# One fp32 pass for every product, and transposes one tile ahead in the feed-forward part

**Trace summary.** How to read it: one execution, slowest core, us unless ns; L and a number is a source line. 1 busy time by engine, 2 the same in 40 slices (tenths; PEclk the granted TensorE clock), 3 DMA queues, 4 the chain that set the end, 5 groups by cost and what they waited for, 6 DMA issues and landing times.

```text
span 657.4 us, 16799 instructions
## 1 busy us (share of the span) xinstructions
PE 617.6 (94%) x4860; PEld 521.8 (79%) x4860; DVE 472.1 (72%) x2315; ACT 502.3 (76%) x1610; POOL 305.4 (46%) x350
## 2 busy tenths in 40 slices
PE   1878999999999999999999999999998999999996
PEld 1656787888878878888887878878777999999995
DVE  5468778757766775776776687666657888888884
ACT  3276867877786787777779678668787999999994
POOL 1133335244343343334343342545336877878773
PEclk9998999999999999999999999999999999999999
DMA  7144201000000100100010010003000000000010
GB/s 200 36 125 167 80 7 46 8 5 27 22 0 15 38 0 5 33 16 4 17 33 0 5 37 12 6 19 105 2 1 8 25 31 24 24 32 24 24 34 32
DMA packets 23601, 21.87 MB, mean 33 GB/s; under 512 B 4928, under 2 KB 22800, under 8 KB 23568
## 3 DMA queue, kind: packets, MB, share of 16 engines
q1 hardware_dynamic: 21664, 18.85, 9.4%
q10 hardware_dynamic: 1904, 2.62, 1.4%
HBM read 10.23 MB, written 4.19 MB: 22 GB/s over the span
## 4 chain that ended last, share of the span: by engine, by line
PE 54%; ACT 21%; DVE 13%; issue 10%; DVEq 1%; DMA 1%; POOL 0%; ACTq 0%
ACT probs L645 15%; PE ps_job L1106 7%; PE ps_job L1108 6%; PE ps_job L1107 6%; PE ps_o L1241 5%; PE ps_o L1242 5%; PE ps_y L1155 4%; PE ps_z L1241 4%; PE ps_z L1242 4%; PE ps_th L1252 4%; PE ps_pt L1136 4%; PE ps_score L1125 4%; DVE xn L910 3%; ACT y_hi L667 2%; DVE probs L870 1%
## 5 line engine op out<-in xcount | busy, mean ns | idle before, releaser
L645 ACT ACTIVATE probs<-probs,neg_max 120x128 f32<-120x128 f32 (+3 forms) x544 | 207.0, 383 | 114.6 <-DVE neg_max L870 114.4
L547 POOL TENSOR_TENSOR probs<-probs,row_rec 120x512 f32<-120x512 f32 (+1 forms) x144 | 134.5, 955 | 279.0 <-DVE row_rec L881 279.0
L645 ACT ACTIVATION_READ_ACCUMULATOR probs<-probs,neg_max 120x1 f32 (+2 forms) x544 | 102.9, 189 | 0.0
L870 DVE CUSTOM_DVE_ANT_0 probs<-ps_score,mask_block 120x128 f32<-120x128 f32 (+1 forms) x416 | 92.5, 281 | 6.5 <-issue 6.3
L574 POOL TENSOR_TENSOR q<-w_raw,gain 128x1024 f32<-128x1024 f32 x32 | 77.3, 2414 | 38.9 <-ACT w_raw L705 38.9
L1155 PE MATMUL ps_y<-pt,v_all 128*64 128x240 f32 (+3 forms) x576 | 71.3, 368 | 12.0 <-ACT pt L657 5.8
L1106 PE MATMUL ps_job<-wo_hi,y_hi 128*128 128x256 f32 x256 | 78.2, 306 | 0.3 <-DVE x_all L847 0.3
L1125 PE MATMUL ps_score<-kb,q 64*120 64x128 f32 (+3 forms) x1088 | 77.6, 281 | 0.8 <-DVE neg_max L870 0.5
L1125 PEld LDWEIGHTS ps_score<-kb,q 64*120 64x120 f32 (+2 forms) x1088 | 64.3, 180 | 15.9 <-issue 9.7
L1108 PE MATMUL ps_job<-wo_hi,y_lo 128*128 128x256 f32 x256 | 72.3, 282 | 0.0
L1107 PE MATMUL ps_job<-wo_lo,y_hi 128*128 128x256 f32 x256 | 72.2, 282 | 0.0
(11 more groups left out here) (144 smaller groups left out, 1488.6 us busy)
## 6 DMA issues: line engine op xcount, KB each, us to landing
x_all<-in_L_attn_X_dram SPq DMA_DIRECT2D x8, 512.0 KB, 3.6
out_dram<-pt SPq DMA_DIRECT2D x32, 128.0 KB, 1.7
w_raw<-in_L_ffn_w_dram SPq DMA_DIRECT2D x2, 1024.0 KB, 5.9
v_all<-v_st SPq DMA_DIRECT2D x16, 112.0 KB
st_wq<-in_L_attn_Wq_dram ACTq DMA_DIRECT2D x1, 1024.0 KB, 8.3
st_wo<-in_L_attn_Wo_dram ACTq DMA_DIRECT2D x4, 256.0 KB, 10.5
v_all<-v_st SPq DMA_DIRECT2D x16, 64.0 KB
v_all<-v_all SPq DMA_DIRECT2D x56, 4.0 KB
```

The lines of the kernel that those rows point to most:

```text
L547: pool.tensor_tensor(p, p, row_rec[0:un.rows, un.slot, 0:2 * un.groups].unsqueeze(2) .to_broadcast([un.rows, 2 * un.groups, un.keys]), ALU ...
L645: last = act.activation(p, p, ACT.Exp, scale=-1.0, bias=neg_max[0:un.rows, un.slot, 2 * r + g:2 * r + g + 1], accum_out=row_sum[0:un.rows, ...
L870: last = dve.tensor_tensor_reduce(probs[0:un.rows, u // 2 % 3, un.slot, group, 0:un.keys], ps_score[g][0:un.rows, col:col + un.keys], mask ...
```

**Starting point.**

| | before |
|---|---|
| time, median of 3 | 659.45 us |
| profiled execution, its time / its span | 659.23 us / 657.4 us |
| PE busy | 617.6 us (94%) |
| ACT busy | 502.3 us (76%) |
| DVE busy | 472.1 us (72%) |
| POOL busy | 305.4 us (46%) |
| first projection product starts at | 19.11 us |
| first scores of batch 0 / of batch 5 | 29.54 us / 311.81 us |
| transposes of two tiles in a row start at | 559.74 us / 564.60 us |

**Task.**

```python
# attention: window of 64 keys and 4 sink keys, causal
h = (x - mean(x)) / sqrt(var(x) + 1e-5)
Q, K, V = h @ Wq, h @ Wk, h @ Wv          # 256 -> 1024, 256, 256
P = softmax(mask(Q K^T / 8))              # 4 query heads share a key head
x = x + (P V) @ Wo                        # 1024 -> 256
# feed-forward: weights quantised to -1, 0, 1 times a scale
h = layer_norm((x - mean(x)) / sqrt(var(x) + 1e-5), ln1_g, ln1_b)
h = gelu(h @ ternary(w1).T + b1)          # 256 -> 1024
h = layer_norm(h, ln2_g, ln2_b)
x = x + h @ ternary(w2).T + b2            # 1024 -> 256
```

**Change tried.** All high and low parts go: weights, transposed rows, attention outputs and hidden rows are kept once in fp32, and each term of a product is one fp32 matmul. The weights are loaded straight to their place; the reordering of Wq's columns, done by copies before, is done by its loads, in pieces of 64 elements. X and F jobs are taken out by ScalarE alone, attention outputs and the transposed hidden rows by VectorE alone. The first batch makes its jobs in an order of its own, and the masks are built earlier. bias1, gain1 and gain2 have buffers of their own and are loaded at the start. In the second part the transposes of tile k-2 stand in step k ahead of the results of tile k-3, on TensorE and on VectorE, and the transposed rows are double-buffered.

```diff
-        wq_hi, wq_lo = (sb(f"wq_{s}", [P, KD, NH * HD], F32R) for s in ("hi", "lo"))
-        wk_hi, wk_lo = (sb(f"wk_{s}", [P, KD, NKV * HD], F32R) for s in ("hi", "lo"))
-        wv_hi, wv_lo = (sb(f"wv_{s}", [P, KD, NKV * HD], F32R) for s in ("hi", "lo"))
-        wo_hi, wo_lo = (sb(f"wo_{s}", [P, KO, D], F32R) for s in ("hi", "lo"))
+        wq = sb("wq", [P, KD, NH * HD])
+        wk = sb("wk", [P, KD, NKV * HD])
+        wv = sb("wv", [P, KD, NKV * HD])
+        wo = sb("wo", [P, KO, D])
...
+        def ht(t):
+            return y_all[:, t % 2 * 2:t % 2 * 2 + 2, :].rearrange("p j t -> p (j t)")
...
+        PRE_AT = {4: [("X", 0, 1), ("X", 1, 1)], 5: [("K", 0, 1), ("Q", 0, 1)], 6: [("Q", 1, 1)],
+                  7: [("Q", 2, 1), ("V", 0, 1)], 8: [("Q", 3, 1), ("V", 1, 1)]}
...
-        ACT_JOBS = [j for j in ORDER if j[0] == "Q" and j[1] not in (3, 7) or j[0] == "T"]
...
+        ACT_JOBS = [j for j in ORDER if j[0] == "Q" and j[1] not in (3, 7) or j[0] in "XTF"]
...
+        def load_queries(eng, pair):
+
+            cols = slice(8 * HD * pair, 8 * HD * (pair + 1))
+            for k in range(KD):
+                for g in range(2):
+                    eng.dma_start(wq[:, k, cols].rearrange("p (j g d) -> p j g d", j=REP, g=2)[:, :, g],
+                                  Wq[k * P:(k + 1) * P, cols].rearrange("p (g j d) -> p j g d", j=REP, g=2)[:, :, g])\
+                       .then_inc(wq_loaded[pair], 16)
...
-            def weight_hi_part(i):
-                hi, src = ((wk_hi, st_wk), (wq_hi, st_wq), (wv_hi, st_wv), (wo_hi, st_wo))[i]
-                act.wait_ge(aw_loaded[i], 64 if i == 3 else 16)
-                if i == 1:
-                    for k in range(KD):
-                        for pair in range(2):
-                            last = act.activation(query_columns(hi, k, pair, False), query_columns(src, k, pair, True),
-                                                  ACT.Copy)
-                else:
-                    last = act.activation(hi[:, :, :], src[:, :, :], ACT.Copy)
-                last.then_inc(hi_ready, 1)
...
+                elif kind == "X":
+                    ins = act.activation(xt[:, i, :], ps[:, :], ACT.Copy)
+                elif kind == "F":
+                    ins = act.activation(fx[:, i, :], ps[:, 0:D], ACT.Copy)
...
-            def y_hi_part(b, d):
-                act.wait_ge(y_mm, at(b, ROUNDS, 2 + d + 1))
-                for toks, cols in output_columns(2 * d):
-                    last = act.activation(by_queries(y_hi, toks), by_rows(cols), ACT.Copy)
-                last.then_inc(y_hi_done, 1)
...
-            def transposed_hi(n, t):
-                if active(n, t):
-                    for h in range(2):
-                        act.wait_ge(th_mm, n * 8 + (2 * t + h + 1))
-                        act.activation(ht_hi[:, 512 * h:512 * h + 512], ps_th[h][:, :], ACT.Copy).then_inc(th_hi, 1)
...
-                transposed_hi(n, k - 3)
                 centre(n, k - 1)
-                rows_hi(n, k + 1)
+                rows(n, k + 1)
                 gelu(n, k)
 
...
-            def y_lo_part(b, d):
-                dve.wait_ge(y_hi_done, at(b, ROUNDS, 2 + d + 1))
+            def y_part(b, d):
+                dve.wait_ge(y_mm, at(b, ROUNDS, 2 + d + 1))
                 for toks, cols in output_columns(2 * d):
-                    last = dve.tensor_tensor(by_queries(y_lo, toks), by_rows(cols), by_queries(y_hi, toks).bitcast(F32),
-                                             ALU.subtract)
+                    last = dve.tensor_copy(by_queries(y_all, toks), by_rows(cols))
...
+            def join_masks():
...
-            def transposed_lo(n, t):
+            def transposed(n, t):
                 if active(n, t):
                     for h in range(2):
-                        dve.wait_ge(th_hi, n * 8 + (2 * t + h + 1))
-                        dve.tensor_tensor(ht_lo[:, 512 * h:512 * h + 512], ps_th[h][:, :],
-                                          ht_hi[:, 512 * h:512 * h + 512].bitcast(F32), ALU.subtract)\
-                            .then_inc(th_free, 1)
+                        dve.wait_ge(th_mm, n * 8 + (2 * t + h + 1))
+                        if not isinstance(n, int) or t >= 2:
+                            dve.wait_ge(o_mm, n * 4 + (1 + t - 1))
+                        dve.tensor_copy(ht(t)[:, 512 * h:512 * h + 512], ps_th[h][:, :]).then_inc(th_free, 1)
...
             def step(n, k):
-                mean(n, k - 1)
-                transposed_lo(n, k - 3)
                 hidden(n, k)
-                rows_lo(n, k + 1)
                 variance(n, k - 1)
+                centred_rows(n, k + 2)
+                mean(n, k)
+                transposed(n, k - 2)
                 result(n, k - 3)
-                centred_rows(n, k + 2)
 
             def drain():
...
-            def split_matmul(dst, terms):
+            def product(dst, terms):
+
                 n = len(terms)
-                for i, (s_hi, s_lo, m_hi, m_lo) in enumerate(terms):
-                    pe.matmul(dst, s_hi, m_hi, start=(i == 0), stop=False)
-                    pe.matmul(dst, s_hi, m_lo, start=False, stop=False)
-                    last = pe.matmul(dst, s_lo, m_hi, start=False, stop=(i == n - 1))
+                for i, (stationary, moving) in enumerate(terms):
+                    last = pe.matmul(dst, stationary, moving, start=(i == 0), stop=(i == n - 1))
...
-                    last = split_matmul(ps[:, 0:D], [(y_hi[:, j, toks], y_lo[:, j, toks], wo_hi[:, REP * pair + j, :],
-                                                      wo_lo[:, REP * pair + j, :]) for j in range(REP)])
+                    last = product(ps[:, 0:D], [(y_all[:, j, toks], wo[:, REP * pair + j, :]) for j in range(REP)])
...
-                        last = ternary_matmul(ps_z[t % 2][:, 512 * h:512 * h + 512],
-                                              [(fx_hi[:, t % 2, i * P:(i + 1) * P], fx_lo[:, t % 2, i * P:(i + 1) * P],
-                                                t1T[:, i, 512 * h:512 * h + 512]) for i in range(KD)])
+                        last = product(ps_z[t % 2][:, 512 * h:512 * h + 512],
+                                       [(fx[:, t % 2, i * P:(i + 1) * P], t1T[:, i, 512 * h:512 * h + 512])
+                                        for i in range(KD)])
...
-                        last = ternary_matmul(ps_o[:, 0:D], [(ht_hi[:, i * P:(i + 1) * P], ht_lo[:, i * P:(i + 1) * P],
-                                                              t2T[:, i, :]) for i in range(4 * h, 4 * h + 4)],
-                                              first=h == 0, final=h == 1)
+                        for i in range(4 * h, 4 * h + 4):
+                            last = pe.matmul(ps_o[:, 0:D], ht(t)[:, i * P:(i + 1) * P], t2T[:, i, :], start=(i == 0),
+                                             stop=(i == KF - 1))
...
             def step(n, k):
-                transposed(n, k - 3)
                 hidden(n, k)
                 rows(n, k + 1)
+                transposed(n, k - 2)
                 results(n, k - 3)
```

More of the change, by code:

```diff
@@ L7 @@
 F32 = mybir.dt.float32
-F32R = mybir.dt.float32r
 ALU = mybir.AluOpType
@@ L76, in layer_kernel @@
         x_all = sb("x_all", [P, NT, D])
-        wq_hi, wq_lo = (sb(f"wq_{s}", [P, KD, NH * HD], F32R) for s in ("hi", "lo"))
-        wk_hi, wk_lo = (sb(f"wk_{s}", [P, KD, NKV * HD], F32R) for s in ("hi", "lo"))
-        wv_hi, wv_lo = (sb(f"wv_{s}", [P, KD, NKV * HD], F32R) for s in ("hi", "lo"))
-        wo_hi, wo_lo = (sb(f"wo_{s}", [P, KO, D], F32R) for s in ("hi", "lo"))
+        wq = sb("wq", [P, KD, NH * HD])
+        wk = sb("wk", [P, KD, NKV * HD])
+        wv = sb("wv", [P, KD, NKV * HD])
+        wo = sb("wo", [P, KO, D])
         w_raw = [sb(f"w_raw{i}", [P, KF * D]) for i in range(2)]
-        t1T = sb("t1T", [P, KD, HID], F32R)
-        t2T = sb("t2T", [P, KF, D], F32R)
+        t1T = sb("t1T", [P, KD, HID])
+        t2T = sb("t2T", [P, KF, D])
         xn = sb("xn", [P, NQ, D])
-        bias1 = xn[:, :, :].rearrange("p n d -> p (n d)")
+        bias1 = sb("bias1", [P, HID])
+        gain1 = sb("gain1", [P, D])
+        gain2 = sb("gain2", [P, HID])
+        h_square = sb("h_square", [P, HID])
+        f_xm = sb("f_xm", [P, 2, D])
+        fx = sb("fx", [P, 2, D])
         bias2 = sb("bias2", [P, D])
@@ L117, in layer_kernel @@
         scale2 = sb("scale2", [P, 4])
[L119 to L124, removed]
         attn = ExitStack()
         with attn:
-            y_hi, y_lo = (sb(f"y_{s}", [P, REP, T], F32R, attn) for s in ("hi", "lo"))
+            y_all = sb("y_all", [P, REP, T], scope=attn)
             pt = sb("pt", [P, 2, 512], scope=attn)
[L131 to L134, removed]
+            xt = sb("xt", [P, KD, T], scope=attn)
             qq = [sb(f"q{i}", [P, T // 2, REP, 2], scope=attn) for i in range(2)]
[L137 to L140, removed]
             v_st = sb("v_st", [P, NQ - 1, NKV * HD], scope=attn)
@@ L165, in layer_kernel @@
```

(197 more changed lines are left out.)

20 lines of the change are left out of this document (removed).

**Estimate beforehand.** The prediction took TensorE to bound both parts. From 659.5 us it took off 72 for the attention part, 8 for the feed-forward part and 6 for the start, giving 573 us, range 558 to 588.

**After the run.** The edit cost 19.5% of the run time.

The changed kernel takes 788.04 us (median of 4 runs, 786.89 to 788.25), against 659.35 us for the kernel before on the same chip: a ratio of 1.195 (95% interval 1.193 to 1.197). The profiled execution has a span of 786.4 us against 657.4.

A forecast was written before the change was run, and what follows sets the result against it.

The forecast's parts named there:

- the price of an fp32 product: Both parts: one fp32 product costs about 0.43 us for 512 columns, 0.215 for 256, cheaper than three or two fp32r products.
- TensorE bounds both parts: Attention and feed-forward parts: TensorE is the limit, busy 69.10 of 70 us and all 40 us, at full clock.
- The rest of the sum: Savings expected: 64 to 80 us in attention, 6 to 9 in feed-forward, 4 to 6 at the start.
- the waits between the engines: Attention part: waits from scores to transposes hold a batch at 46.5 to 48.5 us, against 45.4 by TensorE's saving alone.
- the 4 to 6 us expected of the start: Kernel start: no weight splits and earlier masks let the first projection start near 13 us, not 19.11, saving 4 to 6.
- The order of the transposes: Feed-forward part: transposes one tile ahead keep TensorE from waiting for VectorE's copies, within 6 to 9 us saved in all.
- The way to the slower side: Both parts: 128 distinct weight columns double the fp32 price to 0.86 us for 512; time near 800 us; chance of slower 0.03.

**Why the prediction was wrong.**

The forecast was 573 us (558 to 588), a clear gain; measured were 788 us, 19.5% slower.

**The failed step: the price of an fp32 product.** The forecast took it from a row of the kernel before that shows 8 plain fp32 records of 512 columns in 3.60 us (the products of the layer norm's bias with the weights). It divided by eight and took off the drain of the last one, which gave 0.43 us each, and 0.215 for 256 columns in the same way. But the program issues four products there: two jobs of two terms. Each fp32 product leaves two records in the trace: the changed kernel issues 256 products for the output projection and its page has 512 records. So the price of a product is 0.86 us for 512 columns and 0.43 for 256. An fp32r product costs 0.23 and 0.12. One fp32 product therefore costs 3.7 times one fp32r product and more than three of them (0.86 against 0.69, 0.43 against 0.36), where the forecast had it cheaper than three and slightly cheaper than two. The weight loads do not set this price: the load of a record takes 0.19 us at either width, while the price halves with the columns. The granted clock was 1.00 here, which is 2.4 GHz; 4 x 512 cycles of it are 0.853 us, so the measured 0.86 is about four cycles for a column. The Trainium skill, "FP8 and Floating Point Precision", section "TensorE Precision Notes", says that true fp32 takes four passes through the array. The trace agrees in the time: 0.86 us, in two records of 0.43, is 3.7 times the 0.23 us of one fp32r product.

**This is the main cause of the slowdown, in both parts.** In the feed-forward part a tile has four terms of 512 columns and eight of 256 that took two fp32r products each; it should grow by 4 x (0.86 - 0.46) + 8 x (0.43 - 0.24) = 3.1 us; it went from 4.86 to 7.98. In the attention part a batch has 20 terms of 512 columns and 40 of 256 that took three each; by the prices TensorE's work grows by 20 x (0.86 - 0.69) + 40 x (0.43 - 0.36) = 6.2 us. A batch went from 56.04 to 61.54 us, 5.5 more, and about 0.6 us that TensorE had been idle in a batch before (2.9 us in five batches) was filled. With only the feed-forward products of the kernel before made single fp32 products of the high parts (the low parts left out), the kernel took 760.4 us and a tile 7.98; with only those of the attention part, it took 701.8 us and a batch 61.54. The tile and the batch take what they take in the changed kernel, with nothing else of the change in place. The two runs add 102.2 and 42.5 us to the span, 144.7 together, where the whole change adds 129.0. If the two add up, the rest of the change saved about 16 us; 6.4 us of that lie ahead of the first scores, and the rest was not taken apart.

**That TensorE bounds both parts was right**, and it is why the error went through almost whole: only the 0.6 us of idle time in a batch took up any of it. TensorE was 97% busy after, and 100% in the stretches read from either part.

**The rest of the sum was sound at its own price.** Each term of the changed kernel was issued as two fp32r products (the high parts counted twice, the low parts left out), 0.46 us for 512 columns and 0.24 for 256, close to the price assumed, and the kernel took 594.2 us. A batch took 48.4 us. The forecast had 46.5 to 48.5 at a price lower still, as it expected the waits between the engines (scores, mask, exponentials, normalisation, transposes) to hold back part of the gain; TensorE was idle 4.4 of 70 us there. The first scores stood at 22.5 us instead of 29.5, a little more than the 4 to 6 us expected of the start; with fp32 products in the changed kernel they stood at 26.7. The price assumed was lower by 20 x 0.03 + 40 x 0.025 = 1.6 us a batch and 0.3 us a tile, 22 us in all. Taken off, this leaves an estimate of 572 us, and only if no other engine had come to bind first; TensorE's idle time suggests that some of the 1.6 us a batch would not have arrived.

**The order of the transposes** (one tile ahead) was expected to keep TensorE from waiting for VectorE's copies. With the order alone put back the kernel took 790.1 us, and its ratio overlaps that of the changed kernel. TensorE had no wait in the loop to save, only about 0.46 us at each of the last three tiles. There was little to gain in the kernel before either: its TensorE waited 3.2 us in all for the low parts of these rows, at the last three tiles. The old order with short products was not run.

**The way to the slower side was named, with nearly the right number and the wrong reason.** The forecast said near 800 us if an fp32 product of 512 columns cost 0.86 us, and made that depend on weights of 128 distinct columns as against one repeated column. It gave 6 us more for a batch and 3 for a tile, where 5.5 and 3.1 were measured. The repeated column has nothing to do with it: those products show the same two records of 0.43 us as the ones with distinct columns. A chance of 0.03 for it was far too low, for the counts could be checked: the products of the probabilities with V stood at x576 in the page of before, where the program issues 8 x 18 x 2 = 288.

**What to carry to other kernels.**

Before a price is taken from a group of records, count in the program how many instructions are issued there; with plain fp32 operands the trace holds two records for each matmul. On this chip, where TensorE is the limit, three fp32r products of split operands are cheaper than one fp32 product by a sixth to a fifth, and two are cheaper by nearly half; one fp32 product could be worth it only where the copies that make the parts, not TensorE, set the time; no run here shows such a case. When the price of a replaced instruction carries the whole forecast, its doubling is a rival to be settled by counting, not a remainder.

**What the hardware showed that was not expected.**

- A plain fp32 matmul on 128 rows is two records: 2 x 0.43 us for 512 columns, 2 x 0.215 for 256, also where the weights repeat one column. An fp32r matmul is one record, 0.23 and 0.12 us.
- A transpose of a 128x128 fp32 tile is one record of 0.11 us in a chain (eight from 662.58 to 663.46), though its operands are fp32 as well; 256 of them are issued in the feed-forward loop, and there are 256 records.
- Loading Wq in pieces of 256 bytes did not hold up the start: the first projection product (K) stood at 13.43 us, against 19.11 before, and the Q products followed it without a pause at 16.97. TensorE's last wait ahead of it was for ScalarE's copy of the transposed rows (0.78 us), not for a load.
